# Query and key projections cut in quarters over four steps in place of halves over two, in an attention and feed-forward kernel

## The chip, the cores and the metric

The kernel runs on one core of one Trainium2 chip. The metric is the device time of one launch in microseconds (us), lower is better. Three runs of the kernel before gave 3490.39, 3493.03 and 3494.22 us; the median is 3493.03 us. In the text PE is TensorE with its matmuls, PEld its weight loads, DVE is VectorE, ACT is ScalarE, POOL is GpSimd and SP is the engine that issues most DMAs.

## The reference

One transformer block on 8 images of 30 x 30 tokens (S = 900) with 512 channels, 8 heads of 64 and a hidden width of 2048:

```python
q = heads(x_seq @ w_q + b_q)
k = heads(x_seq @ w_k + b_k)
v = heads(x_seq @ w_v + b_v)
bias = (dist_bias[dist_idx] + dir_bias[dir_idx]).transpose(2, 0, 1)
scores = jnp.einsum('bhid,bhjd->bhij', q, k) / jnp.sqrt(jnp.float32(DK))
attn = jax.nn.softmax(scores + bias[None], axis=-1)
ctx = jnp.einsum('bhij,bhjd->bhid', attn, v)
ctx = ctx.transpose(0, 2, 1, 3).reshape(Bsz, S, d)
attn_out = _layer_norm(ctx @ w_o + b_o + x_seq, ln1_g, ln1_b)
h = jax.nn.gelu(attn_out @ w1 + b1, approximate=False)
ff = h @ w2 + b2
out = _layer_norm(ff + attn_out, ln2_g, ln2_b)
```

## The kernel before

The kernel has two stages. The first (function `attention`, all that the change touches) works through the 8 images one after the other; the second does the output projection, the norms and the feed-forward part. Each float32 operand is split in an upper and a lower part (`x_hi`, `x_lo`), and a product is made of three matmuls: upper by upper, upper by lower and lower by upper. The upper part is a copy by ACT, the lower part a subtraction by POOL or, for x, by DVE.

An image has 8 heads, a head 8 steps t of 120 keys (60 in the last). Text and code write a step (h, t). The PE's program is one list; in a step it issues, in this order:

- S(h, t), the scores: 4 matmuls, in `upper_scores` (L888) and `lower_scores` (L898). DVE adds the bias (`add_bias`, L725), ACT takes the exponential (L585) and copies the upper part p_hi (L591), POOL makes the lower part p_lo (`lower_probs`, L471).
- a piece of a projection, J (`project`, L846), where the table `PROJECT` has the step. A projection of one pair of heads, of q (i = 0) or of k (i = 1), is 24 matmuls: four slices of x (KC = 4) by three products by two halves of the columns.
- F, first scores of the next head (`first_scores`, L871): 2 matmuls, of which DVE takes the maxima (L710). They are at the places that `FIRST` names, before or after the next item.
- W, `weigh_values` (L922 and L926, or L914 for a head's last step): 6 matmuls (4 for the last) that multiply the probabilities of three steps ago (LAG = 3) by v. So in step (h, 0) it is W of (h-1, 5), in (h, 2) W of (h-1, 7), in (h, 3) W of (h, 0).

After a head's last step a transpose T of the maxima follows (L878), and DVE's `spread_max` (L717). T is used below as the border of two heads. Head h here stands for all that lies between two such borders.

Three PSUM buffers st0, st1 and st2 (`ring`) hold S, F, T and J. A planner (`image_order` and the loop behind it) gives each item the buffer that was freed first; `freed` makes PE wait for the engine that read it last. A projection keeps its buffer from its first piece until ACT has copied it out (`stage`, L552), which the planner grants two steps behind its last piece ("staged"). In that time S and F share the two others.

`PROJECT` maps a step to (i, pair, pieces). Before, the heads 1 to 4 have one projection each, a half (12 matmuls) in step 1 and a half in step 2. Head 7 makes the next image's first pair: q with halves in steps 2 and 3, k with halves in steps 5 and 6. A half of head 7's q waits for its slices of the next x, which DVE splits in `lower_x` (L731) in the steps of `LOWER_X`: (6, 7), (7, 0), (7, 1), (7, 2); the semaphore is x_split.

A staged pair is then split for use: `UPPER` names the steps in which ACT copies the upper part of k of the even head, of q, of k of the odd head, `LOWER` those in which POOL subtracts (`lower_pair`, L462 for k and L455 for q). ACT and POOL each work in the order of their program. ACT's `take_context` (L608) in step 2 copies the result ct of the head before, and so waits for W of (h-1, 7). `add_bias` of a step waits for the p_lo of three steps before, since probs has three buffers, and W (h, 0) waits for `take_context`.

SP loads the weights of a projection when the one before in that place is done, and in head 4 loads the next image's x after the last projection of that head.

Of the kernel before, what the change touches and what calls it, by code (L numbers as in the profile page):

```python
# [73 lines left out]
def attention(nc, dram, images, x_hi, x_lo, wv, v_hi, v_lo, k_hi1, q_hi, k_padded, ident, ctx_sb):  # L74

    with ExitStack() as ctx:
# [224 lines left out]
        with nc.Block() as block:  # L301
# [516 lines left out]
            def _(pe):  # L818
# [17 lines left out]
                def project(b, i, c, parts, first=False):  # L836

                    for half in parts:
                        if half == 0:
                            pe.wait_ge(wqk_landed[i], b * (PAIRS * 16) + (c + 1) * 16)  # L840
                        for k in range(half * KC // 2, (half + 1) * KC // 2):
                            if first:
                                pe.wait_ge(first_x_lo, k + 1)
                            for w, xs in ((0, x_hi), (0, x_lo), (1, x_hi)):
                                for n in range(2):
                                    mm = nc.tensor.matmul(staging(b, i, c)[:, n, 0:HALF], w_qk[:, i, w, k, :],  # L846
                                                          xs[:, k, n * HALF:(n + 1) * HALF],
                                                          start=(k == 0 and w == 0 and xs is x_hi),
                                                          stop=(k == KC - 1 and w == 1))
                        if half == 1:  # L850
                            mm.then_inc(qk_ready, 1)
# [804 lines left out]
```

## Time and profile before

| | |
|---|---|
| median of three runs | 3493.03 us |
| the profiled execution, own time | 3489.38 us |
| its span | 3487.7 us |
| mean granted clock of TensorE | 0.986 of full |
| PE busy over the span | 95% |
| DVE, POOL, ACT busy over the span | 56%, 55%, 51% |
| attention stage | from the start to about 1974 us |

The span is what the profile covers; the own time is the device time of the same execution. A busy PE is one with a matmul in flight. The granted clock is 1.00 where the engine ran at 2.4 GHz and 0.50 where it ran at 1.2 GHz. "Idle before" in a row is the time in which the engine had nothing in flight ahead of it, and the name behind the arrow is what ended it.

### The profile page before, as it was taken

What the parts mean: (1) busy time and instruction counts of PE and PEld (TensorE: products, weight loads), DVE (VectorE), ACT (ScalarE), POOL (GpSimd) and SP (SyncE); (2) the same over time, 40 slices, a digit from 0 to 9 for tenths busy, and PEclk for the clock granted to TensorE, in tenths of its full rate; (3) what the DMA queues carried; (4) which work ended last, traced back from release to release, by engine and by line L of the source; (5) the groups of instructions that cost most, each with busy time, mean ns of one, the idle gap of its engine ahead of it and who ended that gap; (6) DMA issues with size and microseconds to landing.
All of it is one profiled execution on the core that took longest, in us unless ns stands there. A gap on an engine that the chain in (4) does not pass through costs nothing. (4 is left out here: it accounts for less than half of the span.)

```text
span 3487.7 us, 48717 instructions
## 1 busy us (share of the span) xinstructions
PE 3300.7 (95%) x15762; PEld 2673.5 (77%) x15762; DVE 1963.3 (56%) x3030; ACT 1763.0 (51%) x2277; POOL 1924.0 (55%) x1137
## 2 busy tenths in 40 slices
PE   6899999999999999999999689999999999999998
PEld 4677767767777777677677488888888888888886
DVE  3675775766766757857667744444444444444443
ACT  2675775775756757757757543332223333322332
POOL 2685776776766857767767634344333333433331
PEclk9999999999999999999999899999999999999999
DMA  6663453544543534535445321111111111111110
GB/s 175 114 147 77 104 131 91 139 95 97 137 98 85 145 77 104 129 93 139 97 100 132 111 67 46 41 41 42 48 36 36 36 45 41 41 45 45 36 30 16
DMA packets 127786, 288.52 MB, mean 83 GB/s; under 512 B 34070, under 2 KB 57878, under 8 KB 127510
## 3 DMA queue, kind: packets, MB, share of 16 engines
q1 hardware_dynamic: 119562, 269.33, 30.7%
q10 hardware_dynamic: 8032, 16.82, 2.1%
q8 instruction: 98, 1.61, 0.2%
q14 instruction: 94, 0.77, 0.1%
HBM read 163.33 MB, written 36.08 MB: 57 GB/s over the span
## 5 line engine op out<-in xcount | busy, mean ns | idle before, releaser
L471 POOL TENSOR_TENSOR p_lo<-probs,p_hi 120x900 fp32r<-120x900 f32 (+1 forms) x512 | 1085.5, 2133 | 456.2 <-ACT p_hi L591 406.1
L725 DVE TENSOR_TENSOR probs<-st,bias 120x900 f32<-120x900 f32 (+1 forms) x512 | 556.3, 1091 | 268.2 <-PE st L898 218.4
L710 DVE CUSTOM_DVE_ANT_0 st<-st,bias 120x900 f32<-120x900 f32 x512 | 561.8, 1105 | 231.4 <-PE st L871 221.1
L1341 ACT ACTIVATE g<-h_ps,b_col 128x384 f32<-128x384 f32 (+1 forms) x304 | 175.7, 578 | 971.2 <-PE h_ps L1531 971.2
L1424 DVE TENSOR_TENSOR h_lo<-g,h_hi 128x384 fp32r<-128x384 f32 (+1 forms) x304 | 213.0, 701 | 755.4 <-ACT h_hi L1346 751.1
L585 ACT ACTIVATE probs<-probs 120x900 f32<-120x900 f32 (+1 forms) x512 | 486.0, 949 | 178.3 <-DVE probs L725 174.5
L591 ACT ACTIVATE p_hi<-probs 120x900 fp32r<-120x900 f32 (+1 forms) x512 | 490.7, 958 | 45.1 <-ACT probs L585 3.1
L1164 POOL TENSOR_TENSOR res<-res,g_row 128x512 f32<-128x512 f32 (+1 forms) x111 | 152.5, 1402 | 474.0 <-PE z_ps L1519 460.3
L1545 PE MATMUL y_ps<-w_hi,h_hi 128*128 128x512 f32 (+1 forms) x912 | 366.6, 402 | 3.5 <-DVE h_lo L1424 2.4
L1545 PE MATMUL y_ps<-w_hi,h_lo 128*128 128x512 f32 (+1 forms) x912 | 359.7, 394 | 0.0
L1545 PE MATMUL y_ps<-w_lo,h_hi 128*128 128x512 f32 (+1 forms) x912 | 359.0, 394 | 0.0
L888 PE MATMUL st<-q_hi,k_hilo 128*120 128x450 f32 (+1 forms) x1024 | 305.7, 380 | 24.5 <-DVE v_f L698 9.8
L871 PE MATMUL st<-k_padded,q_hi 128*120 128x450 f32 x1024 | 291.9, 370 | 14.2 <-DVE maxima L710 7.0
L846 PE MATMUL st<-x_hi,w_qk 128*128 128x450 f32 x1024 | 281.6, 379 | 25.0 <-DVE probs L725 22.8
L898 PE MATMUL st<-q_lom,k_hi 72*120 72x450 f32 (+1 forms) x1024 | 295.8, 370 | 3.5 <-DVE q_lom L717 3.5
L926 PE MATMUL ct<-p_lo,v_hi 120*65 120x450 f32 x896 | 258.9, 370 | 31.2 <-POOL p_lo L471 30.3
L922 PE MATMUL ct<-p_hi,v_hi 120*65 120x450 f32 x896 | 258.0, 369 | 12.2 <-ACT ctx_sb L608 11.6
L922 PE MATMUL ct<-p_hi,v_lo 120*65 120x450 f32 x896 | 256.1, 367 | 0.0
L846 PEld LDWEIGHTS st<-x_hi,w_qk 128*128 128x128 f32 x1024 | 197.0, 195 | 56.3 <-issue 20.9
L888 PEld LDWEIGHTS st<-q_hi,k_hilo 128*120 128x120 f32 (+1 forms) x1024 | 169.6, 177 | 85.2 <-DVE maxima L710 25.0
L871 PEld LDWEIGHTS st<-k_padded,q_hi 128*120 128x120 f32 x1024 | 187.3, 184 | 55.9 <-DVE probs L725 9.9
L1531 PE MATMUL h_ps<-parts_hi,w_hi 128*128 128x384 f32 (+1 forms) x684 | 229.7, 336 | 0.0
(136 smaller groups left out, 6062.5 us busy)
## 6 DMA issues: line engine op xcount, KB each, us to landing
bias<-skew SPq DMA_DIRECT2D x256, 210.9 KB, 4.7
w_qk<-qk_weights SPq DMA_DIRECT2D x60, 512.0 KB, 5.4
q_hi<-q_hi SPq DMA_DIRECT2D x128, 225.0 KB, 3.9
x_lo<-x_t SPq DMA_DIRECT2D x32, 450.0 KB, 5.5
k_hilo<-k_padded SPq DMA_DIRECT2D x64, 225.0 KB, 2.8
k_hi<-k_padded SPq DMA_DIRECT2D x64, 225.0 KB, 4.5
k_hilo<-qk_lo SPq DMA_DIRECT2D x64, 225.0 KB, 3.7
q_lom<-qk_lo SPq DMA_DIRECT2D x64, 225.0 KB, 4.3
```

The lines of the kernel that those rows point to most:

```text
L471: nc.gpsimd.tensor_tensor(p_lo[0:m, s % LO_RING], probs[0:m, s % FULL_RING], p_hi[0:m, s % HI_RING].bitcast(F32), ALU.subtract).then_inc(l ...
L585: nc.scalar.activation(a, a, ACT.Exp).then_inc(exped, 1)
L591: nc.scalar.activation(p_hi[0:m, s % HI_RING], a, ACT.Copy).then_inc(upper_done, 1)
L710: nc.vector.tensor_tensor_reduce(a, a, window(h, TILE, top), 1.0, -3e38, ALU.add, ALU.max, maxima[:, t:t + 1]).then_inc(maxed, 1)
L725: nc.vector.tensor_tensor(halves(probs[0:m, s % FULL_RING, :]), ring[HELD["S", s]][0:m, :, 0:HALF], window(h, m, top), ALU.add).then_inc(b ...
L846: mm = nc.tensor.matmul(staging(b, i, c)[:, n, 0:HALF], w_qk[:, i, w, k, :], xs[:, k, n * HALF:(n + 1) * HALF], start=(k == 0 and w == 0 a ...
L871: mm = nc.tensor.matmul(ring[HELD["F", TILES * h + t]][0:TILE, n, 0:HALF], q_hi[:, t * TILE:(t + 1) * TILE], k_padded[:, h % 2, n * HALF:( ...
L888: nc.tensor.matmul(ring[HELD["S", i]][0:m, n, 0:HALF], k_hilo[:, s, t * TILE:t * TILE + m], q_hi2[:, s, n * HALF:(n + 1) * HALF], start=Tr ...
L898: mm = nc.tensor.matmul(out[0:m, n, 0:HALF], k_hi1[0:DK + TILES, s, t * TILE:t * TILE + m], q_lom[:, s, n * HALF:(n + 1) * HALF], start=Fa ...
L922: nc.tensor.matmul(ct[0:DK + 1, n, 0:HALF], v[0:m, t, h], p_hi[0:m, i % HI_RING, n * HALF:(n + 1) * HALF], start=(t == 0 and v is v_hi), s ...
L926: mm = nc.tensor.matmul(ct[0:DK + 1, n, 0:HALF], v_hi[0:m, t, h], p_lo[0:m, i % LO_RING, n * HALF:(n + 1) * HALF], start=False, stop=(t == ...
L1545: mm = nc.tensor.matmul(y_ps[0:m, s, :], h_t[x][:, f % 2, s * m:(s + 1) * m], w2[w][:, f, :], start=(f + x + w == 0), stop=(f == FC - 1 an ...
```

## The change

The projections of heads 1 to 4 are cut in quarters of 6 matmuls, one slice of x each, and stand in steps 1, 2, 3 and 4. The next image's q in head 7 is in three pieces: a quarter in step 1, a quarter in step 2, both others in step 3. Head 0 and the next k keep the matmuls in each step that they had. `stage` follows the last piece, so in heads 1 to 4 it goes from step 2 to step 4, and the planner frees the buffer after step 6 in place of step 4. The splits of pairs 2 and 3 are later: `UPPER` in steps 5, 6, 7 of heads 2 and 4, and the lower part of the even head's k in step 6; the other entries of `LOWER` stay. The x_split wait counts quarters.

```diff
-                   (1, 1): (0, 2, (0,)), (1, 2): (0, 2, (1,)), (2, 1): (1, 2, (0,)), (2, 2): (1, 2, (1,)),
...
-                   (7, 2): (0, 4, (0,)), (7, 3): (0, 4, (1,)), (7, 5): (1, 4, (0,)), (7, 6): (1, 4, (1,))}
+                   (7, 1): (0, 4, (0,)), (7, 2): (0, 4, (1,)), (7, 3): (0, 4, (2, 3)),
+                   (7, 5): (1, 4, (0, 1)), (7, 6): (1, 4, (2, 3))}
+
+        PROJECT.update({(h, t + 1): (1 - h % 2, (h + 3) // 2 if h % 2 else h // 2 + 1, (t,))
+                        for h in range(1, 5) for t in range(KC)})
...
-                 (2, 3): (2, K_EVEN), (2, 5): (2, Q_BOTH), (2, 6): (2, K_ODD),
+                 (2, 5): (2, K_EVEN), (2, 6): (2, Q_BOTH), (2, 7): (2, K_ODD),
...
-                 (2, 4): (2, K_EVEN), (3, 1): (2, Q_BOTH), (3, 2): (2, K_ODD),
-                 (4, 4): (3, K_EVEN), (4, 7): (3, Q_BOTH), (5, 1): (3, K_ODD)}
+                 (2, 6): (2, K_EVEN), (3, 1): (2, Q_BOTH), (3, 2): (2, K_ODD),
+                 (4, 6): (3, K_EVEN), (4, 7): (3, Q_BOTH), (5, 1): (3, K_ODD)}
...
-                    elif (h, t - 2) in PROJECT and 1 in PROJECT[h, t - 2][2] and (h, t - 2) != (0, 0):
+                    elif (h, t - 2) in PROJECT and KC - 1 in PROJECT[h, t - 2][2] and (h, t - 2) != (0, 0):
...
-                            if 1 in parts and c < PAIRS:
+                            if KC - 1 in parts and c < PAIRS:
                                 stage(b, i, c)
...
-                    for half in parts:
-                        if half == 0:
-                            pe.wait_ge(wqk_landed[i], b * (PAIRS * 16) + (c + 1) * 16)
-                        for k in range(half * KC // 2, (half + 1) * KC // 2):
...
+                    if 0 in parts:
+                        pe.wait_ge(wqk_landed[i], b * (PAIRS * 16) + (c + 1) * 16)
+                    for k in parts:
...
-                            pe.wait_ge(x_split, b * KC + KC // 2 * (max(parts) + 1))
+                            pe.wait_ge(x_split, b * KC + (max(parts) + 1))
```

First place: PE in head 2, from S of step 5 to S of step 6. The names st0 to st2 are the three PSUM buffers; biased is DVE's `add_bias`, maxed DVE's maxima. Before:

```order
L888 MATMUL st2<-q_hi2,k_hilo 120x450 [waits maxed]
L888 MATMUL st2<-q_hi2,k_hilo 120x450
L898 MATMUL st2<-q_lom,k_hi1 120x450 x2
L922 MATMUL ct<-p_hi,v_hi 65x450 [waits upper_done]
L922 MATMUL ct<-p_hi,v_hi 65x450
L922 MATMUL ct<-p_hi,v_lo 65x450 x2
L926 MATMUL ct<-p_lo,v_hi 65x450 [waits lower_done]
L926 MATMUL ct<-p_lo,v_hi 65x450
L871 MATMUL st1<-k_padded,q_hi 120x450 [waits biased]
L871 MATMUL st1<-k_padded,q_hi 120x450
L828 REGISTER_ALU
L888 MATMUL st0<-q_hi2,k_hilo 120x450 [waits maxed]
```

After:

```order
L889 MATMUL st2<-q_hi2,k_hilo 120x450 [waits biased]
L889 MATMUL st2<-q_hi2,k_hilo 120x450
L899 MATMUL st2<-q_lom,k_hi1 120x450 x2
L923 MATMUL ct<-p_hi,v_hi 65x450 [waits upper_done]
L923 MATMUL ct<-p_hi,v_hi 65x450
L923 MATMUL ct<-p_hi,v_lo 65x450 x2
L927 MATMUL ct<-p_lo,v_hi 65x450 [waits lower_done]
L927 MATMUL ct<-p_lo,v_hi 65x450
L830 REGISTER_ALU
L872 MATMUL st0<-k_padded,q_hi 120x450 [waits maxed]
L872 MATMUL st0<-k_padded,q_hi 120x450
L889 MATMUL st2<-q_hi2,k_hilo 120x450 [waits biased]
```

Before, S of step 5 uses st2 and S of step 6 st0, which DVE read an item earlier. After, both use st2, and S of step 6 waits for the bias of S of step 5; the same holds in heads 1, 3 and 4.

Second place: PE in head 7. Before, S of step 2, then the first half of the next q with its wait for the bias of S of step 1 and for x_split, then W of (6, 7):

```order
L888 MATMUL st0<-q_hi2,k_hilo 120x450 [waits max_spread]
L888 MATMUL st0<-q_hi2,k_hilo 120x450
L898 MATMUL st0<-q_lom,k_hi1 120x450 x2
L944 ISA
L840 ISA [waits biased,x_split]
L846 MATMUL st1<-x_hi,w_qk 128x450 [waits wq_part_landed]
L846 MATMUL st1<-x_hi,w_qk 128x450
L846 MATMUL st1<-x_lo,w_qk 128x450 x2
L846 MATMUL st1<-x_hi,w_qk 128x450 x4
L846 MATMUL st1<-x_lo,w_qk 128x450 x2
L846 MATMUL st1<-x_hi,w_qk 128x450 x2
L914 MATMUL ct<-p_lo,v_lo 65x450 [waits lower_done,twice_done]
```

After, from the second quarter in step 2 to the third piece in step 3:

```order
L847 MATMUL st1<-x_hi,w_qk 128x450 [waits x_split]
L847 MATMUL st1<-x_hi,w_qk 128x450
L847 MATMUL st1<-x_lo,w_qk 128x450 x2
L847 MATMUL st1<-x_hi,w_qk 128x450 x2
L915 MATMUL ct<-p_lo,v_lo 65x450 [waits lower_done,twice_done]
L915 MATMUL ct<-p_lo,v_lo 65x450
L915 MATMUL ct<-p_lo,v_hi 65x450 x2
L889 MATMUL st2<-q_hi2,k_hilo 120x450 [waits biased]
L889 MATMUL st2<-q_hi2,k_hilo 120x450
L899 MATMUL st2<-q_lom,k_hi1 120x450 x2
L945 REGISTER_ALU
L847 MATMUL st1<-x_hi,w_qk 128x450 [waits x_split]
```

The first quarter stands in step 1 and takes the buffer that T left, so no piece waits for a bias. 12 of the 24 matmuls stand behind the wait for all four slices, in step 3, before and after; of the 12 ahead of it, 6 go from step 2 to step 1.

Third place: POOL in head 2, from p_lo of step 4 to p_lo of step 7 (the last, of 60 rows). Before:

```order
L471 TENSOR_TENSOR p_lo<-probs,p_hi 120x900
L453 REGISTER_ALU
L462 TENSOR_TENSOR qk_lo<-qk_f,k_padded 64x900
L470 REGISTER_ALU
L471 TENSOR_TENSOR p_lo<-probs,p_hi 120x900
L470 REGISTER_ALU
L471 TENSOR_TENSOR p_lo<-probs,p_hi 120x900
L470 REGISTER_ALU
L471 TENSOR_TENSOR p_lo<-probs,p_hi 60x900
```

After:

```order
L473 TENSOR_TENSOR p_lo<-probs,p_hi 120x900
L472 REGISTER_ALU
L473 TENSOR_TENSOR p_lo<-probs,p_hi 120x900
L472 REGISTER_ALU
L473 TENSOR_TENSOR p_lo<-probs,p_hi 120x900
L455 REGISTER_ALU
L464 TENSOR_TENSOR qk_lo<-qk_f,k_padded 64x900
L472 REGISTER_ALU
L473 TENSOR_TENSOR p_lo<-probs,p_hi 60x900
```

The subtraction of the even head's k goes from behind step 4 to behind step 6. In head 4 it moves in the same way, so that it stands one step ahead of q's.

## Rows read from the trace of the kernel before

**Rows 1.** Windows by engine, heads 2, 3, 5 and 6 of the third image, border to border.

```profile
core 0: us, PE busy (x) PEld busy (x) DVE busy (x) ACT busy (x) POOL busy (x), PEclk, DMA share, GB/s
...
621.95:647.77 25.82, 25.26 (x122) 19.19 (x121) 18.64 (x26) 18.16 (x21) 17.00 (x9) 1.00 0.51 117
647.77:674.85 27.08, 25.41 (x121) 19.12 (x120) 18.41 (x26) 19.76 (x22) 23.16 (x12) 1.00 0.48 112
...
700.69:725.26 24.57, 20.97 (x98) 14.42 (x97) 18.21 (x26) 20.31 (x23) 23.89 (x12) 1.00 0.47 102
725.26:745.79 20.53, 20.10 (x98) 14.72 (x97) 18.05 (x26) 18.42 (x21) 17.23 (x9) 1.00 0.55 122
```

**Rows 2.** Timeline of PE, waits of heads 3 and 5: start, us, operation [idle before].

```profile
650.96 0.63 PE L926 MATMUL ct<-p_lo,v_hi 120*65 120x450 f32 x2 [1.41 <-POOL p_lo L471]
...
671.16 0.56 PE L922 MATMUL ct<-p_hi,v_lo 120*65 120x450 f32 x2
671.81 0.62 PE L926 MATMUL ct<-p_lo,v_hi 120*65 120x450 f32 x2
...
711.73 0.62 PE L922 MATMUL ct<-p_hi,v_hi 120*65 120x450 f32 x2 [0.94 <-ACT ctx_sb L608]
...
719.34 0.63 PE L926 MATMUL ct<-p_lo,v_hi 120*65 120x450 f32 x2 [1.15 <-POOL p_lo L471]
```

**Rows 3.** Timeline of POOL across the borders of heads 2, 3 and 4, 5.

```profile
646.74 2.12 POOL L462 TENSOR_TENSOR qk_lo<-qk_f,k_padded 64x900 fp32r<-64x900 f32 x1
648.82 4.19 POOL L471 TENSOR_TENSOR p_lo<-probs,p_hi 120x900 fp32r<-120x900 f32 x2
...
691.51 2.14 POOL L471 TENSOR_TENSOR p_lo<-probs,p_hi 120x900 fp32r<-120x900 f32 x1 [5.86 <-ACT p_hi L591]
...
706.26 2.14 POOL L471 TENSOR_TENSOR p_lo<-probs,p_hi 60x900 fp32r<-60x900 f32 x1 [0.31 <-ACT p_hi L591]
```

**Rows 4.** Timeline of ACT, head 4: three of its rows.

```profile
688.54 0.92 ACT L608 ACTIVATE ctx_sb<-ct 65x900 f32<-65x900 f32 x1 [5.59 <-PE ct L914]
...
697.32 0.94 ACT L585 ACTIVATE probs<-probs 120x900 f32<-120x900 f32 x1
...
699.21 0.94 ACT L569 ACTIVATE q_hi<-qk_f 128x900 fp32r<-128x900 f32 x1
```

**Rows 5.** Timeline of PE in head 4, step 3 with two buffers, and the next.

```profile
688.27 0.57 PE L871 MATMUL st<-k_padded,q_hi 128*120 128x450 f32 x2
689.01 0.67 PE L888 MATMUL st<-q_hi,k_hilo 128*120 128x450 f32 x2 [0.18 <-DVE maxima L710]
...
691.18 0.59 PE L871 MATMUL st<-k_padded,q_hi 128*120 128x450 f32 x2
691.60 0.58 PE L888 MATMUL st<-q_hi,k_hilo 128*120 128x450 f32 x2
```

**Rows 6.** Timeline of DVE in the same stretch.

```profile
691.95 1.10 DVE L710 CUSTOM_DVE_ANT_0 st<-st,bias 120x900 f32<-120x900 f32 x1 [0.73 <-PE st L871]
...
692.98 1.09 DVE L725 TENSOR_TENSOR probs<-st,bias 120x900 f32<-120x900 f32 x1
```

**Rows 7.** Timeline of PE in head 7, of the second image, then of the third.

```profile
520.52 0.68 PE L846 MATMUL st<-x_hi,w_qk 128*128 128x450 f32 x2 [0.70 <-DVE x_lo L731]
...
753.69 1.11 PE L846 MATMUL st<-x_hi,w_qk 128*128 128x450 f32 x2 [2.41 <-DVE probs L725]
...
755.35 1.70 PE L846 MATMUL st<-x_hi,w_qk 128*128 128x450 f32 x4
```

**Rows 8.** Timeline of DVE, third image's head 7: last split of x.

```profile
756.34 2.35 DVE L731 TENSOR_TENSOR x_lo<-x_lo,x_hi 128x900 fp32r<-128x900 f32 x1
```

**Rows 9.** Windows of PE behind that 2.4 us wait, images 1, 3 and 4.

```profile
276.50:285.00 8.50, 7.63 (x36) 1.00 0.13 29
...
753.60:762.10 8.50, 8.41 (x27) 0.64 0.00 0
994.25:1002.75 8.50, 8.40 (x33) 0.80 0.00 1
```

More of the change, by code:

```diff
@@ L191, in attention @@
         LAG = 3
-        PROJECT = {(0, 0): (0, 1, (0, 1)), (0, 1): (1, 1, (0,)), (0, 2): (1, 1, (1,)),
[3 rows of a table removed]
+        PROJECT = {(0, 0): (0, 1, (0, 1, 2, 3)), (0, 1): (1, 1, (0, 1)), (0, 2): (1, 1, (2, 3)),
+                   (7, 1): (0, 4, (0,)), (7, 2): (0, 4, (1,)), (7, 3): (0, 4, (2, 3)),
+                   (7, 5): (1, 4, (0, 1)), (7, 6): (1, 4, (2, 3))}
+        PROJECT.update({(h, t + 1): (1 - h % 2, (h + 3) // 2 if h % 2 else h // 2 + 1, (t,))
+                        for h in range(1, 5) for t in range(KC)})
         FILLING = [((), (0,)), ((), (1,)), ((2,), (3,)), ((4,), (5,)), ((), (6,)), ((), (7,)), ((), ()), ((), ())]
@@ L206, in attention @@
         UPPER = {(0, 4): (1, K_EVEN), (0, 5): (1, Q_BOTH), (0, 6): (1, K_ODD),
-                 (2, 3): (2, K_EVEN), (2, 5): (2, Q_BOTH), (2, 6): (2, K_ODD),
-                 (4, 3): (3, K_EVEN), (4, 5): (3, Q_BOTH), (4, 6): (3, K_ODD)}
+                 (2, 5): (2, K_EVEN), (2, 6): (2, Q_BOTH), (2, 7): (2, K_ODD),
+                 (4, 5): (3, K_EVEN), (4, 6): (3, Q_BOTH), (4, 7): (3, K_ODD)}
         LOWER = {(0, 5): (1, K_EVEN), (1, 1): (1, Q_BOTH), (1, 2): (1, K_ODD),
-                 (2, 4): (2, K_EVEN), (3, 1): (2, Q_BOTH), (3, 2): (2, K_ODD),
-                 (4, 4): (3, K_EVEN), (4, 7): (3, Q_BOTH), (5, 1): (3, K_ODD)}
+                 (2, 6): (2, K_EVEN), (3, 1): (2, Q_BOTH), (3, 2): (2, K_ODD),
+                 (4, 6): (3, K_EVEN), (4, 7): (3, Q_BOTH), (5, 1): (3, K_ODD)}
         UPPER_X = {(5, 1): 0, (5, 3): 1, (5, 6): 2, (6, 2): 3}
@@ L665, in image @@
                             i, c, parts = PROJECT.get((h, t), (None, None, ()))
-                            if 1 in parts and c < PAIRS:
+                            if KC - 1 in parts and c < PAIRS:
                                 stage(b, i, c)
-                            elif 1 in parts and has_next:
+                            elif KC - 1 in parts and has_next:
                                 stage(b + 1, i, 0)
@@ L836, in project @@
                 def project(b, i, c, parts, first=False):
-                    for half in parts:
-                        if half == 0:
-                            pe.wait_ge(wqk_landed[i], b * (PAIRS * 16) + (c + 1) * 16)
-                        for k in range(half * KC // 2, (half + 1) * KC // 2):
[L842 to L851, printed above, removed]
+                    if 0 in parts:
+                        pe.wait_ge(wqk_landed[i], b * (PAIRS * 16) + (c + 1) * 16)
+                    for k in parts:
+                        if first:
+                            pe.wait_ge(first_x_lo, k + 1)
+                        for w, xs in ((0, x_hi), (0, x_lo), (1, x_hi)):
+                            for n in range(2):
+                                mm = nc.tensor.matmul(staging(b, i, c)[:, n, 0:HALF], w_qk[:, i, w, k, :],
+                                                      xs[:, k, n * HALF:(n + 1) * HALF],
+                                                      start=(k == 0 and w == 0 and xs is x_hi),
+                                                      stop=(k == KC - 1 and w == 1))
+                    if KC - 1 in parts:
+                        mm.then_inc(qk_ready, 1)
                 def project_v(b, t):
@@ L988, in _ @@
                     nc.tensor.matmul(u_bank(j), table, onehot[:, j * CH:(j + 1) * CH], start=True, stop=True).then_inc(u_ready, 1)
-                project(0, 0, 0, (0, 1), first=True)
+                project(0, 0, 0, range(KC), first=True)
                 pe.wait_ge(u_copied, NCH)
-                project(0, 1, 0, (0, 1), first=True)
+                project(0, 1, 0, range(KC), first=True)
                 for k in range(0, KC, 2):
```

1 row of the table PROJECT is left out of this document.

## The prediction, made before the changed kernel was run

> **What bounds the kernel now.** I read the windows from border to border of the heads first. PE is the engine that sets the time: in heads 2 and 3 it is busy for 25.26 and 25.41 of 25.82 and 27.08 us, while DVE, ACT and POOL are busy for 17 to 23 [rows 1]. Two matmuls of 450 columns are issued every 0.41 us (691.18 to 691.60) [rows 5]. A head with a projection has 120 of them, 60 x 0.41 = 24.6 us, one without has 96, 19.7 us. What a head has above that is border and waits: 1.2 us in head 2, 2.5 in head 3, 4.9 in head 5, 0.8 in head 6 [rows 1]. So the change can win only in the waits of PE, and the timeline of PE tells which they are: in head 3 a wait of 1.41 us for POOL's p_lo and a small one of 0.24 (0.65 us between two issues in place of 0.41), in head 5 waits for `take_context` (0.94) and for p_lo (1.15) [rows 2]. A listed wait costs some 0.15 us more than it shows, as the stream has to start again: between 688.27 and 689.01 there is 0.74 us, 0.33 more than 0.41, for a listed 0.18 [rows 5].
>
> Why POOL is late there, its timeline shows: the subtraction for the even head's k runs at 646.74, ahead of p_lo of step (2, 5), which then ends at 648.82 + 4.19 / 2 = 650.9, and PE goes on at 650.96 [rows 2, 3]. Yet POOL has time: it sat idle for 5.86 us before 691.51 [rows 3], because ACT waited 5.59 us for W of (3, 7) [rows 4], which stands behind both halves of the projection. Head 4 repeats head 2, the others in their turn; the eight images repeat each other in these waits.
>
> **The change, part by part.** Matmuls, copies, subtractions and DMAs are the same in number and size. Only waits can come or go.
>
> *Head 3's border.* The subtraction now stands behind p_lo of (2, 6). p_lo of (2, 5) is then 2.1 us earlier [rows 3] against a wait of 1.41, so the wait goes: 1.41 + 0.15 = 1.56 us. What is late next: p_lo of (2, 7), by 2.1 us. It is needed in step (3, 2), and ahead of that W stand now two quarters, 12 matmuls, 2.46 us [rows 5], that weren't ahead of p_lo (2, 5). Covered, by 0.3 us and what POOL had in hand; if that cover failed, it would cost up to 2.1. The subtractions in steps 1 and 2 of head 3 meet steps of 18 matmuls and more, 3.7 us, against POOL's 2 x 2.13 in them and 2.13 in steps 3 and 4, so POOL is level by step 5. With it the small wait at 671.81 goes, 0.24 [rows 2], and I take the same for head 1, which has the same two subtractions. Heads 1 and 3: 1.56 + 0.48 = 2.04 us an image, bounds 1.4 and 2.2.
>
> *Two buffers for two steps more.* In heads 1 to 4, S of step 6 uses the buffer of S of step 5. Between the issue of F of step 4 and that S stand S, W and F, 12 matmuls, 2.46 us. DVE needs from the end of that F: 0.36 until its maxima start (691.95, F issued until 691.59), 1.03 until the bias (692.98), 1.09 for it, 0.06 to release [rows 5, 6], 2.54 us. So PE waits 0.08, and with the restart I take 0.17. Lower bound 0, upper bound the 0.33 of the two-buffer wait that the trace has [rows 5]. For heads 1 to 3: 0.5 us an image; head 4's is in the next term. In steps 4 and 5 a quarter stands between, and the wait is covered.
>
> *Heads 4 and 5.* Take head 4's border, 674.85, as zero. Before, POOL starts the last p_lo of head 4 at 706.26 [rows 3], 31.4, and from there it runs six operations of 2.13 (q's subtraction, two p_lo, k's subtraction, the p_lo of (5, 2)) that end at 719.3 and release PE at 719.34 [rows 2]. After, S of (4, 5) has as many matmuls ahead of it as before, all 24 of the projection among them; before, S of (4, 4) is issued from 691.60 [rows 5], and 16 matmuls later, 3.3 us, S of (4, 5) is done at 694.9, 20.0. Maxima and bias follow until 21.6 by the chain above. ACT has no backlog then: W of (3, 7) stands 12 matmuls earlier, and steps 3 and 4 are 3.7 us long against ACT's 1.9 (697.32 to 699.21 is one exponential with its copy [rows 4]). From 21.6 ACT does three of these, the last with a copy more (1.9, 1.9 and 3.1), and two copies for the pair (0.85 each): 30.2. POOL has the p_hi of (4, 6) from 26.3, does its p_lo and k's subtraction until 30.5, and starts the last p_lo, 0.9 earlier than before. The border comes 0.1 later. All that follows in head 5 hangs on POOL, so head 5 ends 0.9 earlier: I take 0.86 us. Bounds: 0 if ACT or POOL stays as late as now, 1.4 if the border's waits vanish too. One thing gets worse in shape. From 30.2 ACT has the odd k's copy, two exponentials with copies, the next x's copy and `take_context` (0.9): 0.85 + 3.8 + 0.85 + 0.9, to 36.6. PE has from the border at 25.9 38 matmuls, 0.3 of border and a wait of 0.7 for the last p_lo: it is there at 34.8. Where PE had several waits near 1 us, it has one of about 0.7 and then one of about 1.85.
>
> *The next x is loaded later*, behind the fourth quarter in step (4, 4) in place of (4, 2), some 4.6 us. Its first reader is ACT in step (5, 1), more than 15 us later. I cost it at nothing; if the load were late, ACT and then POOL in head 5 would be.
>
> *Head 7.* The last split of x ends at 756.34 + 2.35 = 758.7, 12.9 us behind the border (745.79) [rows 1, 8], whatever PE does, since DVE goes from one split to the next. PE waits 2.4 us for the bias of S ahead of the first half (all seven images, 2.41 in the third) and, where the clock holds, as in the second image, again for that split until 520.52 (0.70) [rows 7]. After, the first two quarters run early, but the last 12 matmuls can't start before the same split. The two waits become one of some 3.3 us, and nothing is won. What can change is the clock. Behind the wait of 2.4 us TensorE is granted 1.00 in three of the seven images that have a next one, and a mean of 0.64, 0.80, 0.83 and 0.80 over 8.5 us in the others (three of the seven rows are shown) [rows 9]: stretches at 1.2 GHz, four matmuls taking 1.70 us [rows 7]. A mean of 0.64 over 8.5 us is 6.1 us at half, so 3.1 us of work lost, 0.80 is 1.7; the four lose 7.9 together, of which the split's wait hides 0.85 each: 4.5 us now. After, the wait is longer, and nothing behind it hides a loss. I take six falls of seven at the mean of 2.0: 12, less the 4.5, is 7.5 us more. Bounds: -4.5 (no fall) and +17 (seven at 3.1).
>
> The Trainium skill, "TensorE: Matmul & The Clock Gate", Part 1, has the rule: "the default state is throttled, and activity releases the throttle", and its section on HAM oscillation says that each starved stretch can throttle the engine anew, the price being paid each time. By that rule alone the one long wait falls in every image: seven, 9.5 us more. The trace agrees that waits near 2.4 us can do it [rows 9].
>
> *Head 5's new wait* of 1.85 us lies between the 1.41 of head 3, behind which no image lost its clock, and 2.42, behind which four of seven did. I take one fall of 2 us in all: 2. Bounds 0 and 8 x 3.1 = 25.
>
> **Sum.** An image: 2.04 - 0.5 + 0.86 = 2.4 us, eight images 19 us less; the clock 7.5 + 2 = 9.5 more. Net 10 us less (9.7). Against the profiled execution, 3489.38 us with a span of 3487.7, that is 3479.7. That execution is 3.7 us below the median of the three runs, so I forecast a median of 3493.03 - 10 = 3483 us.
>
> **The rivals.**
> *The clock doesn't mind.* PE is fully busy up to the wait in head 7, and three of seven images kept the clock at 2.4 us. Then 19 to 23.5 us are won: 3474 to 3470. Against it: the wait grows by 0.9 us. 0.15.
> *Waits move, but stay.* The p_lo chain of head 5 is as long as now (six POOL operations in a row, with k's and q's subtractions one step apart) and the two-buffer wait costs 0.33: 19 - 7 - 5 = 7 us won, 9.5 lost, 3495. For it: POOL is busy for 23.89 of head 5's 24.57 us [rows 1]. Against it: its chain starts from ACT, which is freed earlier. 0.22.
> *Slower, by the clock.* Both long waits, in head 7 and in head 5, bring the clock to 1.2 GHz in every image: 15 falls. From a mean loss of (19 + 4.5) / 15 = 1.6 us each the gain is gone; at the 3.1 of the third image it would be 46.5 - 4.5 - 19 = 23 us slower, 3516. For it: four of seven falls already behind 2.4. Against it: no fall behind 1.41, and most falls cost 1.7. 0.12.
>
> **How the numbers follow.** The forecast has 0.51, by itself 3477 to 3489. 0.2% is 7 us, about what a measurement of this kernel tells from no change: under 3486 is faster, up to 3500 the same. Faster: three quarters of the forecast and the first rival, 0.53. Same: the rest of the forecast, most of the second rival and a little of the third, 0.33. Slower 0.14. The range is 3470 to 3500.
>
> **What would show it.** Right: no wait for p_lo in step (3, 0), head 3 at about 25.4 us, head 2 at about 25.9; head 5 near 23.7, with a wait of nearly 2 us for ctx_sb; ACT's wait for ct in step 2 shorter by 2.5; in head 7 one wait of 3.3 us for x_lo, and a mean clock below 1.00 behind it in most images. Wrong: p_lo waits in the even heads or at step (3, 2), a wait for qk_f (the buffer not copied out), for x_hi in head 5, or an attention stage that isn't shorter while the clock is as before.

## The result, and the profile of the changed kernel

The changed kernel took 3483.28 us (median of 13 runs, 3481.93 to 3491.46), the kernel before beside it 3490.19 (13 runs, 3487.51 to 3494.92). The ratio is 0.9983, with a 95% interval of 0.9975 to 0.999: some 6 us faster, and 0.25% at most. The forecast was 3483, 10 us less than the median of 3493.03 that it started from; the two medians measured side by side are 6.9 us apart.

The head of the page of the changed kernel, with the busy times by engine:

```profile
span 3480.9 us, 48724 instructions
PE 3308.6 (95%) x15762; PEld 2679.6 (77%) x15762; DVE 1957.8 (56%) x3030; ACT 1768.3 (51%) x2277; POOL 1926.3 (55%) x1137
```

The span fell from 3487.7 by 6.8 us, while every engine has as many operations as before. PE has matmuls in flight for 3308.6 us in place of 3300.7, about what the stretches at the lower clock cost further down. The windows of heads 2, 3, 5 and 6 of the third image, border to border, columns as in [rows 1]:

```profile
621.80:647.82 26.02, 25.46 (x122) 19.12 (x121) 18.80 (x26) 18.22 (x20) 16.91 (x8) 1.00 0.51 116
647.82:673.15 25.33, 25.16 (x121) 19.20 (x120) 17.98 (x25) 19.96 (x22) 23.36 (x12) 1.00 0.52 120
699.12:722.91 23.79, 20.91 (x98) 14.49 (x97) 17.94 (x25) 20.21 (x23) 22.82 (x12) 1.00 0.49 107
722.91:743.45 20.54, 20.13 (x97) 14.72 (x96) 18.05 (x26) 18.43 (x21) 17.25 (x9) 1.00 0.55 122
```

Against [rows 1] head 3 went from 27.08 to 25.33 us and head 5 from 24.57 to 23.79. Head 2 is 0.20 longer, head 6 the same. The timeline of PE shows which waits are behind that (start, us, operation, and in brackets the idle time before it and what ended it):

```profile
647.82 0.37 PE L879 MATMUL st<-ident,maxima 120*8 120x120 f32 x2
...
694.36 0.57 PE L872 MATMUL st<-k_padded,q_hi 128*120 128x450 f32 x2
694.83 0.67 PE L889 MATMUL st<-q_hi,k_hilo 128*120 128x450 f32 x2
695.35 0.58 PE L899 MATMUL st<-q_lom,k_hi 72*120 72x450 f32 x2
...
709.95 0.62 PE L923 MATMUL ct<-p_hi,v_hi 120*65 120x450 f32 x2 [1.53 <-ACT ctx_sb L610]
...
717.00 0.63 PE L927 MATMUL ct<-p_lo,v_hi 120*65 120x450 f32 x2 [0.68 <-POOL p_lo L473]
...
756.41 1.12 PE L847 MATMUL st<-x_hi,w_qk 128*128 128x450 f32 x2 [2.99 <-DVE x_lo L733]
...
758.07 1.64 PE L847 MATMUL st<-x_hi,w_qk 128*128 128x450 f32 x4
```

The 1.41 us for p_lo around the border of head 3 [rows 2] are gone: behind 647.82 no wait of that size stands. The new two-buffer wait stands at step 6; the rows from 694.36 on show it in head 4. S is issued 0.47 us behind F, and the next pair 0.52 us behind that, in place of 0.41 each: 0.17 us, too little to be listed as idle time. The 0.18 us for maxima in step 3 [rows 5] is a wait of the kernel before, and it is there after the change too (0.19). Head 5 has its one long wait for ctx_sb (1.53), and head 7 its one wait for x_lo (2.99), behind which four matmuls take 1.64 us in place of some 0.8: the engine is at 1.2 GHz in place of 2.4, which is called a fall of the clock below. How often that happens is told by windows of PE. The first four are of 8.5 us behind the wait of head 7, in the first to fourth image, the last three of 8.5 us behind the border of head 0 in the second, third and eighth image (us, busy, granted clock, DMA):

```profile
281.10:289.60 8.50, 8.47 (x34) 0.80 0.32 92
518.70:527.20 8.50, 8.46 (x41) 1.00 0.34 92
756.40:764.90 8.50, 8.49 (x35) 0.82 0.34 92
995.40:1003.90 8.50, 8.47 (x35) 0.82 0.34 92
...
329.62:338.12 8.50, 7.53 (x35) 1.00 0.02 5
565.77:574.27 8.50, 7.72 (x29) 0.80 0.02 5
...
1760.50:1769.00 8.50, 8.05 (x38) 1.00 0.05 13
```

In head 7 six of seven images fell to a mean of 0.80 to 0.82, against four of seven before with one at 0.64 [rows 9]. Behind the border of head 0 five fell (third to seventh image), against two before.

**Where the 6.4 us of the attention stage are.** The last border of the last image stands at 1941.75 us before and at 1935.36 after. The stretches between borders, summed over the images named, account for it (us, after less before):

| stretch | images | difference |
|---|---|---|
| head 0 | 1 to 8 | +4.9 |
| head 1 | first | +1.9 |
| head 1 | 2 to 8 | +0.5 |
| head 2 | 1 to 8 | +1.3 |
| head 3 | 1 to 8 | -13.5 |
| head 4 | 1 to 8 | +1.0 |
| head 5 | 1 to 8 | -5.8 |
| head 6 | 1 to 8 | 0.0 |
| head 7 with the V phase | 1 to 7 | +3.4 |

So heads 2 to 5 win 17.0 us, and 10.7 are given back, 8.3 of them (4.9 and 3.4) in the two stretches where the clock falls more often than before.

### The profile page after: what moved, and what is told of

It is laid out like the page before. It is cut to its first block and busy times, and to the rows that moved or that the text cites. A ratio compares the mean times of both kernels' runs of the same rounds, so it can differ in the third digit from the quotient of the medians.

```text
span 3480.9 us, 48724 instructions
## 1 busy us (share of the span) xinstructions
PE 3308.6 (95%) x15762; PEld 2679.6 (77%) x15762; DVE 1957.8 (56%) x3030; ACT 1768.3 (51%) x2277; POOL 1926.3 (55%) x1137
## 5 line engine op out<-in xcount | busy, mean ns | idle before, releaser
L847 PE MATMUL st<-x_hi,w_qk 128*128 128x450 f32 x1024 | 299.0, 386 | 27.1 <-DVE x_lo L733 20.7
```

## The experiments

Times are medians beside the kernel before on the same chip. Its medians were 3488.45 (first four runs), 3488.8 (next four), 3487.08 (three) and 3489.76 (last). "Head n" is its length in the third image, and the rows shown are from there unless another is named.

**1. The later splits alone.** The tables of the change on the kernel before, with the halves kept.

```diff
-                 (2, 3): (2, K_EVEN), (2, 5): (2, Q_BOTH), (2, 6): (2, K_ODD),
-                 (4, 3): (3, K_EVEN), (4, 5): (3, Q_BOTH), (4, 6): (3, K_ODD)}
+                 (2, 5): (2, K_EVEN), (2, 6): (2, Q_BOTH), (2, 7): (2, K_ODD),
+                 (4, 5): (3, K_EVEN), (4, 6): (3, Q_BOTH), (4, 7): (3, K_ODD)}
...
-                 (2, 4): (2, K_EVEN), (3, 1): (2, Q_BOTH), (3, 2): (2, K_ODD),
-                 (4, 4): (3, K_EVEN), (4, 7): (3, Q_BOTH), (5, 1): (3, K_ODD)}
+                 (2, 6): (2, K_EVEN), (3, 1): (2, Q_BOTH), (3, 2): (2, K_ODD),
+                 (4, 6): (3, K_EVEN), (4, 7): (3, Q_BOTH), (5, 1): (3, K_ODD)}
```

> The kernel before with only the splits of pairs 2 and 3 moved as in the change (halves stay). Theory S, that the place of the subtraction of k alone made the wait at head 3's border: head 3 falls from 27.1 to about 25.5 us as in the changed kernel, since p_lo of (2, 5) is free of it and p_lo of (2, 7) is covered by the half in step (3, 1). Heads 2 and 4 stay at 25.8. Head 5 doesn't win, because ACT is still held by W of (3, 7) behind both halves and then gets its copies later: 24.5 to 25.5 in place of 24.6. In all 8 x 1.6 = 13 us faster, less up to 7 for head 5: 3477 to 3485. Theory Q, that the quarters made POOL punctual: head 3 stays near 27.1 and the time within 3 us of the kernel before.

Measured: 3475.93 us, ratio 0.9965 (0.9953 to 0.9978), faster than the whole change by about 6 us; the two intervals (this one ends at 0.9978, that of the change begins at 0.9975) barely overlap. Head 3 is 25.45, head 5 23.92, heads 2 and 4 as before. The theory of the splits held; the 0.65 us won in head 5 it had not expected. POOL at head 3's border:

```profile
641.66 6.33 POOL L471 TENSOR_TENSOR p_lo<-probs,p_hi 120x900 fp32r<-120x900 f32 x3 [1.19 <-ACT p_hi L591]
...
650.38 2.12 POOL L462 TENSOR_TENSOR qk_lo<-qk_f,k_padded 64x900 fp32r<-64x900 f32 x1
```

p_lo of (2, 5), the last of the three, ends at 648.0, 0.4 us behind the border (647.54); before it ended 3.1 behind its border, at 650.9 [rows 1, 3]. Against the kernel before, the stretches of this run sum to -0.7 us in head 0 and -0.8 in head 7, where the whole change has +4.9 and +3.4, so most of what the change wins less than these splits alone stands in the two stretches with the falls.

**2. The quarters alone** in heads 1 to 4, with halves in head 7 and the even head's k subtraction behind step 4 as before (against the kernel before, cut; the line that makes the quarters is that of the change).

```diff
+                   (7, 2): (0, 4, (0, 1)), (7, 3): (0, 4, (2, 3)),
...
-                 (2, 3): (2, K_EVEN), (2, 5): (2, Q_BOTH), (2, 6): (2, K_ODD),
+                 (2, 4): (2, K_EVEN), (2, 5): (2, Q_BOTH), (2, 6): (2, K_ODD),
```

> Quarters in heads 1 to 4 alone: head 7 as before, the subtraction of the even k behind step 4 as before (ACT's copies follow the later staging: steps 4, 5, 6). Theory S: p_lo of (2, 5) is again behind the subtraction, so a p_lo wait of 1 to 1.4 us comes back at head 3's border, head 3 at 26.5 to 27; heads 2 and 4 at 25.9 to 26.0 for the two buffers; head 5 gains from ACT being freed earlier, 23.7 or less. In all within 4 us of the kernel before. Theory Q: head 3 at 25.3 as in the changed kernel, 14 to 17 us faster.

**3. The change with halves in head 7** (against the kernel after).

```diff
-                   (7, 1): (0, 4, (0,)), (7, 2): (0, 4, (1,)), (7, 3): (0, 4, (2, 3)),
+                   (7, 2): (0, 4, (0, 1)), (7, 3): (0, 4, (2, 3)),
```

> The changed kernel with head 7's next q in halves again in steps 2 and 3. Heads 1 to 5 are as in the changed kernel. Theory C, that the one long wait for the split of x costs clock: two waits of 2.4 and 0.7 us come back, the clock falls behind them in 3 to 5 of 7 images in place of 6 of 7, and the kernel is 3 to 5 us faster than the changed one: near 3479. The falls behind the border of the images (head 0) stay at 2 to 6 of 7, as their wait of 1.3 us is the same. Theory N, that the waits of head 7 don't matter: within 1 us of the changed kernel.

**4. The pieces of head 7 alone** on the kernel before, whose heads 1 to 4 keep their halves.

```diff
+                   (7, 1): (0, 4, (0,)), (7, 2): (0, 4, (1,)), (7, 3): (0, 4, (2, 3)),
```

> The kernel before with only head 7's next q as in the change: a quarter each in steps 1 and 2, both others in step 3. Theory C: nothing is won, one wait of 3 us for the split of x, the clock falls in 5 to 7 of 7 images: 2 to 6 us slower than the kernel before, 3492 to 3496. Rival, that matmuls moved ahead are time won in head 7: 3 us faster.

Measured, runs 2 to 4: 3509.6 (ratio 1.0064, 1.005 to 1.0077), 3509.16 (1.0063, 1.0049 to 1.0077) and 3507.69 (1.0057, 1.0043 to 1.007). All three are slower by 19 to 21 us, for one reason that no theory had. PE in head 7 of run 3:

```profile
764.69 1.11 PE L847 MATMUL st<-x_hi,w_qk 128*128 128x450 f32 x2 [5.37 <-DVE probs L727]
```

and of run 4:

```profile
761.18 1.11 PE L847 MATMUL st<-x_hi,w_qk 128*128 128x450 f32 x2 [4.39 <-DVE probs L727]
```

The next q goes to a fixed buffer (st1, `HELD` in the planner), and the other items rotate through all three. When heads 1 to 4 hand their buffer back two steps later, the rotation arrives in head 7 shifted by one: in step 2 the fixed buffer is then the one that S has just been issued to (5.37 us until its bias is done), in step 1 it is free. In the kernel before it is step 1 that meets it (4.39 us, run 4). So the quarters of heads 1 to 4 and the early start in head 7 need each other, and neither was a part that could be had alone. Run 2 still tells one thing: head 3 is 25.33 and head 5 23.77, so quarters remove head 3's wait as well as later splits do. Runs 3 and 4 were meant to price the clock behind two waits against one, and can't: they have one longer wait, behind which the clock fell in all seven images of each.

**5. The kernel after, with the next x split a step sooner**, its first slice in step 5 of head 5.

```diff
-        LOWER_X = {(6, 7): 0, (7, 0): 1, (7, 1): 2, (7, 2): 3}
+        LOWER_X = {(5, 5): 0, (6, 7): 1, (7, 0): 2, (7, 1): 3}
```

> The changed kernel with the four splits of the next x on DVE in steps (5, 5), (6, 7), (7, 0), (7, 1) in place of (6, 7), (7, 0), (7, 1), (7, 2). Theory G, that only the last split holds head 7's q: that split ends about 3.3 us sooner after the border, the wait of 3.0 us in step (7, 3) shrinks below 0.5, no clock falls there: 7 x 3.0 us of wait and 5 to 8 us of clock, less up to 1 us in each head 5, where DVE does 2 us more beside POOL: 20 to 28 us faster than the changed kernel, 3455 to 3463. Rival, that PE is then held by the p_hi or p_lo of head 7 or by DVE in head 5: under 10 us faster.

Measured: 3460.09, ratio 0.9919 (0.9906 to 0.9933). The wait for x_lo is gone, head 7 with the V phase goes from 60.19 to 55.70, and no image's clock falls there, as theory G said. Head 5 gets 1.25 us longer (25.04) and head 6 0.4. PE and, ahead of it, DVE in head 5 of this kernel:

```profile
718.74 0.37 PE L879 MATMUL st<-ident,maxima 120*8 120x120 f32 x2 [1.24 <-DVE maxima L712]
...
714.65 1.96 DVE L733 TENSOR_TENSOR x_lo<-x_lo,x_hi 128x900 fp32r<-128x900 f32 x1
716.53 1.08 DVE L727 TENSOR_TENSOR probs<-st,bias 120x900 f32<-120x900 f32 x1
```

DVE has no idle time behind step 5, so the split pushes the last maxima back, and the border waits for them.

**6. The kernel after, with x's first copy a step later**, behind `take_context`. **7. The same, and the odd head's last k subtraction** of pair 3 not in (5, 1) but in (6, 1).

```diff
-        UPPER_X = {(5, 1): 0, (5, 3): 1, (5, 6): 2, (6, 2): 3}
+        UPPER_X = {(5, 2): 0, (5, 3): 1, (5, 6): 2, (6, 2): 3}
```

> The changed kernel with ACT's copy of the first slice of the next x in step (5, 2), behind take_context, in place of (5, 1). Theory P, that head 5 hangs on POOL's row of p_lo and subtractions: the wait for ctx_sb falls from 1.5 to about 0.7 us, the wait for p_lo of (5, 2) grows from 0.7 to about 1.5, head 5 stays at 23.8 us and the time within 2 us of the changed kernel. Rival A, that ACT's queue is what costs: head 5 at 22.9, 7 us faster.

> As the run before, and besides the subtraction of the odd head's k of pair 3 on POOL goes from step (5, 1) to (6, 1). Theory P: one operation of 2.1 us leaves the row ahead of p_lo of (5, 2), both waits of head 5 nearly vanish, head 5 at 22.0 to 22.4 us: 11 to 14 us faster than the changed kernel, if head 6 (20.5 us, POOL busy for 17.2 of it) takes it without a wait. Rival: head 6 grows by what head 5 wins.

Measured: 3483.81 us (ratio 0.9986, 0.9977 to 0.9995) and 3470.03 (0.9943, 0.9929 to 0.9956). The wait for ctx_sb halves in run 6, and the next one takes it over:

```profile
710.97 0.62 PE L923 MATMUL ct<-p_hi,v_hi 120*65 120x450 f32 x2 [0.70 <-ACT ctx_sb L610]
718.81 0.63 PE L927 MATMUL ct<-p_lo,v_hi 120*65 120x450 f32 x2 [1.14 <-POOL p_lo L473]
```

Head 5 stays at 23.72: POOL's chain sets its end, as the prediction said ("all that follows in head 5 hangs on POOL"). With one subtraction fewer in that chain head 5 is 21.91, and head 6, which now has it, 0.7 longer.

**8. The buffer handed back one step sooner** in heads 1 to 4 of the kernel after.

```diff
+                    elif h in range(1, 5) and t == KC + 1:
+                        yield "staged", 2 * PROJECT[h, t - 1][1] + PROJECT[h, t - 1][0]
```

> The changed kernel with the projection's buffer given back by the planner one step behind its last piece in heads 1 to 4, not two. Theory B, that the 0.15 us a head by which heads 2 and 4 grew is the two-buffer wait of step 6: heads 2 and 4 go from 25.97 back to 25.8, head 1 to 25.3, in all 3 to 5 us faster than the changed kernel. Rival: the first user of the buffer then waits for ACT's copy, and nothing or less than nothing is won.

Measured: 3480.16, ratio 0.9973 (0.9963 to 0.9982); its interval overlaps that of the change, so a difference between the two is not shown. Heads 1 to 4 are 0.19, 0.19, 0.17 and 0.14 us shorter than with the change, which sizes the two-buffer wait, but the rotation shifts again and puts a wait of 1.16 us for probs into head 7, step 1. The later wait for x_lo there is shorter by as much (1.86 in place of 2.99).

**9. Everything that had helped at once** (the lines of runs 5, 7 and 8 together).

> The changed kernel with the three edits together: first split of the next x in (5, 5) and the others a step sooner, ACT's copy of the first slice in (5, 2), the odd k's subtraction of pair 3 in (6, 1), and the buffer given back one step sooner. If the waits they remove are independent, their gains against the changed kernel add: about 23 (splits of x), 13 (head 5) and 3 (buffer): 3442 to 3449. Rival: the split of x in head 5 and the freed p_lo row share DVE and POOL, and head 5 keeps above 23 us: 3450 to 3456.

Measured: 3459.19, ratio 0.9924 (0.991 to 0.9938), no better than run 5 alone. Both theories missed. PE at the border of head 6 and in head 7:

```profile
717.34 0.37 PE L881 MATMUL st<-ident,maxima 120*8 120x120 f32 x2 [1.14 <-DVE maxima L714]
...
743.98 0.67 PE L849 MATMUL st<-x_hi,w_qk 128*128 128x450 f32 x2 [1.37 <-DVE probs L729]
```

Two waits eat the gain: the split in (5, 5) on a busy DVE, and run 8's shifted rotation, which in run 8 was hidden by the later wait for x_lo and is bare here. Head 7 is 57.62, not 55.70, and in two of the seven images the clock falls behind that 1.37 us.

**10. The halves with all the rest** (later splits, runs 5 and 7). **11. The quarters with splits as early as their staging allows** (the diff is of run 11 against the change; run 10 has the lines of runs 1, 5 and 7).

```diff
-                 (2, 5): (2, K_EVEN), (2, 6): (2, Q_BOTH), (2, 7): (2, K_ODD),
-                 (4, 5): (3, K_EVEN), (4, 6): (3, Q_BOTH), (4, 7): (3, K_ODD)}
+                 (2, 4): (2, K_EVEN), (2, 5): (2, Q_BOTH), (2, 6): (2, K_ODD),
+                 (4, 4): (3, K_EVEN), (4, 5): (3, Q_BOTH), (4, 6): (3, K_ODD)}
```

> The kernel before with its halves, the later splits of pairs 2 and 3, and the first two of these edits. Theory Q2, that quarters are worth their place once head 7's long wait is gone: here the first half of head 7's q still waits 2.4 us for the bias of S (7, 1), behind two splits of x, and the clock still falls there; ACT is freed later in head 4: 3454 to 3462, 8 to 18 us slower than all edits with quarters. Rival S2, that later splits are all that the change brought: within 4 us of all edits with quarters.

> The changed kernel with the splits of pairs 2 and 3 as early as staging allows (ACT in steps 4, 5, 6, the even k's subtraction behind step 4 as before). Theory E, that either part alone removes the wait at head 3's border, since with quarters POOL has nothing left over at step 4: head 3 at 25.3, head 5 at 23.8, within 2 us of the changed kernel (3482 to 3486). Rival S: a p_lo wait of 1 us or more at head 3's border, 8 us or more slower.

Measured: 3476.14 (ratio 0.9969, 0.9957 to 0.9981) and 3481.46 (0.9984, 0.9975 to 0.9993). With halves, the splits of x can come as early as they like: the next q waits 2.43 us for a bias in step 2 of head 7, and head 7 stays at 59.42. The expectation of 3454 to 3462 fell, though the 17 us to run 9 are within the 8 to 18 that it named. Run 11 has the time of the change, and head 3 is 25.34 with quarters and early splits. POOL there:

```profile
643.21 2.13 POOL L464 TENSOR_TENSOR qk_lo<-qk_f,k_padded 64x900 fp32r<-64x900 f32 x1
645.30 2.14 POOL L473 TENSOR_TENSOR p_lo<-probs,p_hi 120x900 fp32r<-120x900 f32 x1
```

The subtraction is again ahead of p_lo of (2, 5), but starts 3.8 us ahead of the border (647.01) in place of 1.0 [rows 1, 3], and that p_lo is done 0.4 behind it. Either half of the change removes head 3's wait, the second adds nothing to it.

**12. The gains at places where they add.** The kernel after with run 7's two moves and x's first split in head 6.

```diff
-                 (4, 6): (3, K_EVEN), (4, 7): (3, Q_BOTH), (5, 1): (3, K_ODD)}
-        UPPER_X = {(5, 1): 0, (5, 3): 1, (5, 6): 2, (6, 2): 3}
-        LOWER_X = {(6, 7): 0, (7, 0): 1, (7, 1): 2, (7, 2): 3}
+                 (4, 6): (3, K_EVEN), (4, 7): (3, Q_BOTH), (6, 1): (3, K_ODD)}
+        UPPER_X = {(5, 2): 0, (5, 3): 1, (5, 6): 2, (6, 2): 3}
+        LOWER_X = {(6, 3): 0, (6, 7): 1, (7, 0): 2, (7, 1): 3}
```

> The kernel after, with three things that were measured apart: the next x's first copy in step (5, 2) and the odd head's k subtraction in (6, 1), as in the run that reached 3470.0, and its splits a step sooner, as in the run that reached 3460.1, but the first of them in step (6, 3) in place of (5, 5). The buffer is handed back as in the kernel after. Theory D (the two gains add, and in the run with everything they were lost at two places: the split in (5, 5) stands on VectorE in a head where it has no idle time and brings a wait of 1.14 us for maxima at head 6's border, and the buffer handed back a step sooner brings a wait of 1.37 us for probs in head 7, step 1): VectorE is idle for 0.96, 0.33 and 0.75 us around step (6, 3), together about the 1.97 us of one split. Head 5 stays at 21.9 us, head 6 goes from 21.2 to 21.3 to 22.0, head 7 with the V phase from 60.4 to 55.6, and the median is 3437 to 3447. Theory D0 (the whole stretch from head 5 to the V phase is held by one chain on VectorE and POOL, and what is won in one head comes back in the next): the median stays at 3455 to 3462, with head 6 at 23 us or more or a wait in head 7.

Measured: 3443.37 us (4 runs, 3442.42 to 3445.49), ratio 0.9868 (0.9851 to 0.9884), the best of all: 46 us under the kernel before, 40 under the change. Theory D held. The head of its page, the window of its head 6, and DVE around the split:

```profile
span 3443.8 us, 48724 instructions
...
713.11:734.94 21.83, 20.52 (x97) 14.57 (x96) 19.82 (x27) 18.21 (x21) 19.59 (x10) 1.00 0.52 114
...
724.10 1.10 DVE L712 CUSTOM_DVE_ANT_0 st<-st,bias 120x900 f32<-120x900 f32 x1 [0.93 <-PE st L872]
725.12 1.88 DVE L733 TENSOR_TENSOR x_lo<-x_lo,x_hi 128x900 fp32r<-128x900 f32 x1
726.92 1.08 DVE L727 TENSOR_TENSOR probs<-st,bias 120x900 f32<-120x900 f32 x1
```

Head 5 is 21.93, head 6 21.83, head 7 with the V phase 55.80, and no clock falls in head 7. The split did not land in the idle 0.93 us but behind the maxima after it, and still cost only 0.6 us over run 7's head 6 (21.22).

## Why the prediction was right, and where it missed

**Head 3's border: right.** No wait for p_lo, 25.33 where about 25.4 was forecast. The eight images gained 13.5 us, 1.69 each, against 1.56 + 0.24 less the 0.17 of the two-buffer wait, 1.63. Covered, as forecast, was the p_lo of step (2, 7). The cause named, the even k's subtraction ahead of p_lo, is borne out by run 1, where only the splits of pairs 2 and 3 are moved and POOL finishes that p_lo 2.7 us sooner against the border; ACT's copies move with the subtraction there, and the two were not tried apart. That quarters do the same with the subtraction in its old place (run 11) was not seen.

**Head 1: missed.** "I take the same for head 1" gave 0.24 less 0.17, a gain of 0.07 an image; measured is a loss of 0.06 (0.5 over seven images). The small p_lo wait did go and the new wait at step 6 came, but a third one came too, in step 2 (rows of the kernel after, then of the kernel before):

```profile
602.43 0.57 PE L872 MATMUL st<-k_padded,q_hi 128*120 128x450 f32 x2
602.94 0.68 PE L889 MATMUL st<-q_hi,k_hilo 128*120 128x450 f32 x2
603.46 0.58 PE L899 MATMUL st<-q_lom,k_hi 72*120 72x450 f32 x2
...
603.87 0.57 PE L871 MATMUL st<-k_padded,q_hi 128*120 128x450 f32 x2
604.28 0.59 PE L888 MATMUL st<-q_hi,k_hilo 128*120 128x450 f32 x2
604.71 0.58 PE L898 MATMUL st<-q_lom,k_hi 72*120 72x450 f32 x2
```

The two steps between issues are 0.51 and 0.52 us in place of 0.41 and 0.43, 0.19 us more. What ends it the rows don't name.

**The two-buffer wait: right, its size in part by luck.** 0.17 forecast; head 2 is 0.16 longer in the mean of its images (1.3 / 8), and run 8 takes 0.14 to 0.19 away in each of heads 1 to 4. The working has a wait of 0.08 and elsewhere 0.15 for the restart, which is 0.23; why it took 0.17 it doesn't say.

**Heads 4 and 5: right in mechanism, a third too large.** 0.86 forecast, (5.8 - 1.0) / 8 = 0.60 measured; in the seven images with a next one it is 0.79 - 0.14 = 0.65. ACT's wait for ct in step 2 of head 4 is 2.5 us shorter, as forecast (3.10 for 5.59 [rows 4]), and the border of head 5 0.13 late, for 0.1. ACT's row for that wait, and POOL's for p_lo of (4, 6), k's subtraction and the last p_lo:

```profile
684.35 0.92 ACT L610 ACTIVATE ctx_sb<-ct 65x900 f32<-65x900 f32 x1 [3.10 <-PE ct L915]
...
699.72 2.12 POOL L473 TENSOR_TENSOR p_lo<-probs,p_hi 120x900 fp32r<-120x900 f32 x1 [0.59 <-ACT p_hi L593]
701.81 2.13 POOL L464 TENSOR_TENSOR qk_lo<-qk_f,k_padded 64x900 fp32r<-64x900 f32 x1
703.90 2.14 POOL L473 TENSOR_TENSOR p_lo<-probs,p_hi 60x900 fp32r<-60x900 f32 x1
```

From head 4's border at 673.15, POOL gets p_hi of (4, 6) after 26.57 us, where 26.3 was worked out, and starts the last p_lo after 30.75, where 30.5 was: 0.66 earlier than before and not 0.9. Head 5 ends 0.65 earlier, so the path was right, and the term missed by what ACT is later. "Nearly 2 us" for ctx_sb is 1.53, where 1.85 was worked out. Run 1 wins the same 0.65 us with halves, so the reason given, that ACT is freed earlier by moving W ahead, is not needed for it; the later splits are enough. And run 6 shows that this wait was not what held head 5.

**The clock: the sign right, place and size wrong.** The term was 7.5 us for head 7 and 2 for head 5. Head 7 fell in six of seven images, as taken, but each fall cost 1.3 us (60.23 in the mean of the six, 58.97 in the image without one), where 2.0 was taken as the mean of [rows 9]. That mean held one image at 0.64, and there was none such now, so the term came to 3.4. In head 5 no image fell behind 1.53 us. In run 1, with 1.55 us at that place, one of eight did (sixth image, with the window behind it):

```profile
1422.17 0.62 PE L922 MATMUL ct<-p_hi,v_hi 120*65 120x450 f32 x2 [1.55 <-ACT ctx_sb L608]
...
1422.10:1430.60 8.50, 8.43 (x34) 0.80 0.40 83
```

With the two falls behind 1.37 us in run 9, the "no fall behind 1.41" that the prediction leaned on is what one kernel did and no bound. And five in place of two fell behind the border of head 0, 4.9 us, at a place the prediction did not look at. The waits there are the same before and after, about 1.0 us for v_f and 0.5 for q_lom. The Trainium skill, "TensorE: Matmul & The Clock Gate", Part 1, has each starved stretch as a possible new throttling, and by that rule alone the forecast had seven falls in head 7. This trace has six, behind 2.95 to 2.99 us, and none behind the 2.88 us of the second image; runs 5 and 12, where that wait is gone, have none. That there are more falls in another head with no new wait, the trace shows and does not explain.

**One term was not in the sum:** 1.9 us in head 1 of the first image, where PE waits 7.09 us for q_lom's DMA in place of 5.46. Over the twelve other kernels this stretch goes from 1.2 us shorter to 4.4 longer than before, and run 12, whose program is that of the change up to head 5, has the 4.4. So it is put down to the execution and not to the change.

**The sum.** Heads: 19 forecast, 16.5 measured without the first image's head 1. Clock: 9.5 forecast, 8.3 measured (3.4 + 4.9), from other places. The one-off makes the rest, 6.4 in place of 9.7. That the time of 3483 is met to 0.3 us is luck: the forecast took off 3 us too much, and it started from a median 2.8 us above the one measured beside the change.

**The rivals.** "The clock doesn't mind" and "slower, by the clock" are out with six short falls. Of "waits move, but stay" one part is true: POOL's chain is what holds head 5 (run 7).

**What stayed open.** Why the clock falls in head 0 behind equal waits, and so whether the 4.9 us belong to the change. Over the fourteen kernels it fell there in 0 to 6 of the six images from the second to the seventh, with none in runs 4 and 11 and six in runs 2 and 3. In the eighth, where the wait for v_f is 0.56 us, it fell in no kernel. Nor does any run say why the odds differ behind equal waits in head 7: behind 2.4 us it fell in four of seven images before, in six in run 1 and in all seven in run 10.

## What to carry to other kernels

A buffer handed back later shifts a rotation, and its price can stand several heads further on: follow which buffer each later step meets before taking a change apart or putting two together. Two cures of one wait don't add either: here the later splits alone take head 3's wait away, and were measured some 6 us faster than splits and quarters together, at the edge of what the intervals tell. When gains don't add, look for the wait that the one leaves bare and the other had hidden, and move the cause to where its engine has idle time: the same split cost a border in head 5 and 0.6 us in head 6. Removing a wait ahead of another (run 6) wins nothing; the engine whose chain is longest (POOL, run 7) tells what to move.
